# Node stage of a graph layer: rows normalised two tiles ahead and behind the key wrap, first loads and weight splits reordered

### What does this kernel compute?

```python
xn  = layernorm(x)                                  # 6250 x 256
xt  = xn @ weight                                   # rows that the graph part gathers later
qkv = (xn @ Wqkv.T + bqkv).reshape(B, N, 3, H, D)   # H = 8 heads of 32
qn  = normalize(q * scale) * (scale * temperature)
kn  = normalize(k) * scale
v1  = concat([ones, v]);  vN = v1 / N
kv_mod = einsum('bhni,bhnj,bhne->bhije', kn, kn, vN)   # summed over all nodes
kv     = einsum('bhnd,bhne->bhde', kn, vN)
x = x + graph_part(xt, src, dst) + mix_part(qn, kv, kv_mod, temperature)
x = x + experts(layernorm(x))
```

### Which lines change?

ScalarE's normalisation of a row tile moves within its step. Before, it stood near the end of step t and handled tile t + 3, just after VectorE had given that tile's scale and offset. After, it stands right behind the wrap of the keys, ahead of the copy of the queries, and handles tile t + 2, whose scale and offset came one step earlier. The prologue is reordered too: the load of the third row tile goes ahead of the loads of the query and value weights; the biases and the two index arrays are loaded by GpSimd's queue; a first square root on ScalarE stands ahead of the loop; the splits of the weights stand behind the steps of the first tiles, the graph weights last; and the transposes of the indices follow the first projections.

```diff
--- before.py
+++ after.py
@@ -228,7 +228,7 @@
         p_acc = [ps("p_acc0"), ps("p_acc1")]
         p_sum = ps("p_sum")
 
-        s_cst, s_w, s_wk, s_wqv, s_bias = sem("s_cst"), sem("s_w"), sem("s_wk"), sem("s_wqv"), sem("s_bias")
+        s_cst, s_w, s_wk, s_wqv, s_bias, s_temp = sem("s_cst"), sem("s_w"), sem("s_wk"), sem("s_wqv"), sem("s_bias"), sem("s_temp")
         s_init, s_zero = sem("s_init"), sem("s_zero")
         s_ild, s_if, s_it, s_idx_a = sem("s_ild"), sem("s_if"), sem("s_it"), sem("s_idx_a")
         s_prep, s_whi = sem("s_prep"), sem("s_whi")
@@ -280,20 +280,17 @@
                 wqkv = wqkvT.rearrange("(k p) n -> p k n", p=128)
                 sp.dma_start(w_raw[:, :, W_XT:W_XT + D], wg.rearrange("(k p) n -> p k n", p=128)).then_inc(s_w, 16)
                 sp.dma_start(w_raw[:, :, W_K:W_K + D], wqkv[:, :, D:2 * D]).then_inc(s_wk, 16)
+                sp.wait_ge(s_x[0], 16)
+                sp.dma_start(x_all[:, 2, :], x_v[:, 2, :]).then_inc(s_x[0], 16)
                 sp.dma_start(w_raw[:, :, 0:D], wqkv[:, :, 0:D]).then_inc(s_wqv, 16)
                 sp.dma_start(w_raw[:, :, D:2 * D], wqkv[:, :, 2 * D:3 * D]).then_inc(s_wqv, 16)
-                for t in (2, 3):
-                    sp.wait_ge(s_x[t % 2], 16 * (t // 2))
-                    sp.dma_start(x_all[:, t, :], x_v[:, t, :]).then_inc(s_x[t % 2], 16)
-                for n, a in enumerate((src, dst)):
-                    sp.dma_start(idx_raw[:, n, :], a.rearrange("(t p) -> t p", p=PT)).then_inc(s_ild, 16)
-                for t in (4, 5):
+                for t in (3, 4, 5):
                     sp.wait_ge(s_x[t % 2], 16 * (t // 2))
                     sp.dma_start(x_all[:, t, :], x_v[:, t, :]).then_inc(s_x[t % 2], 16)
                 for g in range(G):
                     for r in range(R):
                         sp.dma_start(temp_p[HD * r:HD * r + HD, 0, g:g + 1],
-                                     temp[R * g + r:R * g + r + 1].partition_broadcast(HD)).then_inc(s_bias, 16)
+                                     temp[R * g + r:R * g + r + 1].partition_broadcast(HD)).then_inc(s_temp, 16)
                 sp.wait_ge(s_init, 2)
 
                 def step(t, u, div):
@@ -321,7 +318,11 @@
                 pool.memset(ss[:, :, 0:H, 1:2], (EPS / SCALE) ** 2).then_inc(s_init, 1)
                 pool.memset(ss[:, :, H:2 * H, 1:2], EPS ** 2).then_inc(s_init, 1)
                 pool.memset(kv[:, :, :, 0:1], 1.0).then_inc(s_init, 1)
-                pool.wait_ge(s_bias, 16 * H)
+                for at, c0 in ((2 * D, D), (0, 0), (D, 2 * D)):
+                    pool.dma_start(b_raw[:, at:at + D], bqkv[c0:c0 + D].partition_broadcast(128)).then_inc(s_bias, 16)
+                for n, a in enumerate((src, dst)):
+                    pool.dma_start(idx_raw[:, n, :], a.rearrange("(t p) -> t p", p=PT)).then_inc(s_ild, 16)
+                pool.wait_ge(s_temp, 16 * H)
                 pool.tensor_tensor(temp_p[:, 1, :], temp_p[:, 0, :], temp_p[:, 0, :], ALU.mult).then_inc(s_bp, 1)
                 pool.tensor_scalar(temp_p[:, 2, :], temp_p[:, 0, :], 0.5, None, ALU.mult).then_inc(s_bp, 1)
 
@@ -351,10 +352,8 @@
                 act.dma_start(cst[:], consts).then_inc(s_cst, 16)
                 for n, a in enumerate((attn_r, attn_l)):
                     act.dma_start(attn[:, n, :], a.partition_broadcast(128)).then_inc(s_w, 16)
-                act.dma_start(b_raw[:, 0:D], bqkv[0:D].partition_broadcast(128)).then_inc(s_wqv, 16)
-                act.dma_start(b_raw[:, D:2 * D], bqkv[2 * D:3 * D].partition_broadcast(128)).then_inc(s_wqv, 16)
-                act.dma_start(b_raw[:, 2 * D:3 * D], bqkv[D:2 * D].partition_broadcast(128)).then_inc(s_wk, 16)
                 act.wait_ge(s_init, 6)
+                act.activation(norm[:, 0, 0:1], eps_t[:], ACT.Sqrt).then_inc(s_init, 1)
 
                 def step(t, u, div):
                     if inside(t, TILES):
@@ -367,6 +366,12 @@
                         act.wait_ge(s_kc, t + 1)
                         act.activation(qk_ext[:, u, H:2 * H, HD:KX], qk_ext[:, u, H:2 * H, 0:ND],
                                        ACT.Copy).then_inc(s_wrap, 1)
+                    if inside(t + 2, TILES):
+                        act.wait_ge(s_nmr, t + 3)
+                        wait(act, s_tp, t + 1)
+                        act.activation(xn[:, u, :], x_all[:, t + 2, :], ACT.Identity, bias=nmr[:, u:u + 1],
+                                       scale=rstd[:, u:u + 1]).then_inc(s_xn, 1)
+                    if inside(t, TILES):
                         act.wait_ge(s_qvmm, t + 1)
                         act.activation(qk_ext[:, u, 0:H, 0:HD], p_qv[0:PT, 0:D].rearrange("p (h d) -> p h d", d=HD),
                                        ACT.Copy).then_inc(s_qc, 1)
@@ -389,11 +394,6 @@
                         act.wait_ge(s_ssm, t + 1)
                         wait(act, s_rn, t - 1)
                         act.activation(norm[:, u, :], ssm[:, u, :], ACT.Sqrt).then_inc(s_norm, 1)
-                    if inside(t + 3, TILES):
-                        act.wait_ge(s_nmr, t + 4)
-                        wait(act, s_tp, t + 2)
-                        act.activation(xn[:, 1 - u, :], x_all[:, t + 3, :], ACT.Identity, bias=nmr[:, 1 - u:2 - u],
-                                       scale=rstd[:, 1 - u:2 - u]).then_inc(s_xn, 1)
                     if inside(t + 2, TILES):
                         act.wait_ge(s_tp, t + 3)
                         wait(act, s_xtmm, t + 1)
@@ -401,17 +401,18 @@
                         act.activation(xT_hi[:, u, :, :].rearrange("p k n -> p (k n)"),
                                        p_t[u][:, 0:2 * PT], ACT.Copy).then_inc(s_hi, 1)
                 step(-3, 1, lambda d, n: (d - 3) // n)
-                act.wait_ge(s_w, 48)
-                act.activation(w_hi[:, :, W_XT:W_XT + D], w_raw[:, :, W_XT:W_XT + D], ACT.Copy).then_inc(s_whi, 1)
                 step(-2, 0, lambda d, n: (d - 2) // n)
-                act.wait_ge(s_wk, 32)
+                act.wait_ge(s_wk, 16)
                 act.activation(w_hi[:, :, W_K:W_K + D], w_raw[:, :, W_K:W_K + D], ACT.Copy).then_inc(s_whi, 1)
+                step(-1, 1, lambda d, n: (d - 1) // n)
                 act.wait_ge(s_prep, 5)
                 act.activation(attn_cols(w_hi), attn_cols(w_raw), ACT.Copy).then_inc(s_whi, 1)
-                act.wait_ge(s_wqv, 64)
+                act.wait_ge(s_bias, 48)
                 act.activation(b_two[:], b_raw, ACT.Copy).then_inc(s_whi, 1)
+                act.wait_ge(s_wqv, 32)
                 act.activation(w_hi[:, :, 0:2 * D], w_raw[:, :, 0:2 * D], ACT.Copy).then_inc(s_whi, 1)
-                run(act, -1, TILES, step)
+                act.activation(w_hi[:, :, W_XT:W_XT + D], w_raw[:, :, W_XT:W_XT + D], ACT.Copy).then_inc(s_whi, 1)
+                run(act, 0, TILES, step)
                 act.wait_ge(s_kv, TILES)
                 act.wait_ge(s_bp, 2)
                 for g in range(G):
@@ -434,7 +435,7 @@
                         if last and bias:
                             at, width, first = bias
                             if first:
-                                pe.wait_ge(s_whi, 4)
+                                pe.wait_ge(s_whi, 3)
                                 pe.wait_ge(s_prep, 8)
                             pe.matmul(to[:, 0:width], ones64[:], b_two[:, at:at + width], start=False, stop=False)
                         mm = pe.matmul(to, xT[:, u, k, :], w[:, k, c0:c0 + n], start=i == 0, stop=last)
@@ -463,30 +464,32 @@
                                               ident[0:PT, 0:PT])
                         mm.then_inc(s_tp, 1)
                     if first:
-                        turn_over(4)
-                        turn_idx()
+                        turn_over(7)
                     if inside(t, TILES):
                         pe.wait_ge(s_hi, t + 1)
                         pe.wait_ge(s_lo, t + 1)
                         wait(pe, s_alr, t - 1)
                         wait(pe, s_kk, KK * (t - 1))
                         if first:
-                            pe.wait_ge(s_whi, 3)
+                            pe.wait_ge(s_whi, 2)
                             pe.wait_ge(s_prep, 7)
                         project(p_k[u][0:PT, 0:D + GH], u, W_K, D + GH, s_kmm, (2 * D, D, first))
                         if first:
-                            pe.wait_ge(s_whi, 5)
+                            pe.wait_ge(s_whi, 4)
                             pe.wait_ge(s_prep, 9)
                         wait(pe, s_qc, t)
                         wait(pe, s_v, t)
                         project(p_qv[0:PT, :], u, 0, 2 * D, s_qvmm, (0, 2 * D, False))
                         if first:
+                            pe.wait_ge(s_whi, 5)
                             pe.wait_ge(s_prep, 10)
                         project(p_t[u][0:PT, XT0:XT0 + TW], u, W_XT, TW, s_xtmm)
                         if first:
-                            pe.wait_ge(s_idx_a, 1)
+                            turn_idx()
```

(43 more changed lines are left out.)

### What did one profiled run look like?

How to read it: one execution, slowest core, us unless ns; L and a number is a source line. 1 busy time by engine, 2 the same in 40 slices (tenths; PEclk the granted TensorE clock), 3 DMA queues, 4 the chain that set the end, 5 groups by cost and what they waited for, 6 DMA issues and landing times. The chain is left out here.

```text
span 1290.3 us, 29452 instructions
## 1 busy us (share of the span) xinstructions
PE 1127.5 (87%) x9711; PEld 900.8 (70%) x9711; DVE 950.6 (74%) x2168; ACT 725.8 (56%) x1662; POOL 707.1 (55%) x708
## 2 busy tenths in 40 slices
PE   5888888888949998988989898864999998999993
PEld 4656656656637776766767676653999997998993
DVE  6777777777847987888788887763567675777763
ACT  3444444444538775656656565523666665666662
POOL 3877777777847676766767766540023131132133
PEclk9999999999969998989999998975999998999997
DMA  3212112111141111111111112313023232233200
GB/s 112 77 63 64 61 61 64 61 62 59 33 56 31 35 42 42 41 43 36 42 44 41 41 40 52 111 39 106 33 80 104 57 106 83 57 95 98 65 15 15
DMA packets 70672, 76.41 MB, mean 59 GB/s; under 512 B 30079, under 2 KB 59878, under 8 KB 70477
## 3 DMA queue, kind: packets, MB, share of 16 engines
q1 hardware_dynamic: 42904, 55.55, 14.6%
q0 software_dynamic: 26688, 18.67, 6.2%
q10 hardware_dynamic: 1008, 1.29, 0.4%
HBM read 42.22 MB, written 35.80 MB: 60 GB/s over the span
## 5 line engine op out<-in xcount | busy, mean ns | idle before, releaser
L865 ACT ACTIVATE sq<-p_sel 128x500 f32<-128x500 f32 (+1 forms) x425 | 227.2, 577 | 97.4 <-PE p_sel L944 94.6
L1338 POOL DMA_INDIRECT out<-res,token x64 | 98.7, 1542 | 312.1 <-DVE res L1511 297.5
L332 POOL TENSOR_TENSOR feat<-qk_ext 125x544 f32<-125x544 f32 x150 | 178.8, 1222 | 34.3 <-ACT qk_ext L368 34.3
L944 PE MATMUL p_sel<-q_hlT,sel 128*128 128x250 f32 x800 | 179.4, 328 | 13.0 <-ACT sq L865 12.9
L944 PEld LDWEIGHTS p_sel<-q_hlT,sel 128*128 128x128 f32 x800 | 125.4, 196 | 54.3 <-ACT sq L865 33.4
L1456 DVE TENSOR_TENSOR h_lo<-h,h_hi 128x492 fp32r<-128x492 f32 x128 | 85.0, 668 | 103.6 <-ACT h_hi L1364 99.0
L1435 PE MATMUL p_o<-w_hi,h_hi 128*123 128x256 f32 x512 | 146.6, 286 | 5.0 <-DVE h_lo L1456 4.9
L1435 PE MATMUL p_o<-w_hi,h_lo 128*123 128x256 f32 x512 | 144.3, 282 | 0.0
L1435 PE MATMUL p_o<-w_lo,h_hi 128*123 128x256 f32 x512 | 144.2, 282 | 0.0
L500 PE MATMUL p_acc<-feat,v 125*32 125x512 f32 x800 | 105.1, 597 | 30.9 <-POOL kv L339 30.9
L1360 ACT ACTIVATE h<-p_h,b_now 128x492 f32<-128x492 f32 x128 | 85.2, 666 | 77.2 <-PE p_h L1412 67.9
(11 more groups left out here) (215 smaller groups left out, 2953.0 us busy)
## 6 DMA issues: line engine op xcount, KB each, us to landing
q_all<-in_w SPq DMA_DIRECT2D x16, 1024.0 KB, 9.6
slots<-blank SPq DMA_DIRECT2D x24, 334.4 KB
slot_rows<-slots SPq DMA_DIRECT2D x16, 501.6 KB
table<-t_st SPq DMA_DIRECT2D x50, 127.0 KB
x_all<-in_x SPq DMA_DIRECT2D x50, 125.0 KB
out<-row SPq DMA_DIRECT2D x25, 250.0 KB
out<-res,token POOLq DMA_INDIRECT x64, 5.2
q_all<-in_b SPq DMA_DIRECT2D x1, 984.0 KB
```

The lines of the kernel that those rows point to most:

```text
L332: pool.tensor_tensor(products(u, h, h + 1), held_k(u, h, h + 1), shifted_k(u, h, h + 1), ALU.mult).then_inc(s_kkp, 1)
L865: act.activation(o, p_sel[k % 3][:, 0:n], ACT.Square).then_inc(s_sqd, 1)
L944: mm = pe.matmul(bank[:, c * NP:(c + 1) * NP], sel[:, (head % 2) * CH + ch, :], q_hlT[:, p, head // 2, :], start=True, stop=True)
L1338: pool.indirect_dma_start(out, bass.IndirectOffsetOnAxis(ap=token[:, (2 * p + b - 2) % 4, i:i + 1], axis=0), res[:, b, i, :], None, bounds ...
```

### What were the times without the change?

| | |
|---|---|
| time, median of 3 runs | 1290.72 us (1289.62 to 1294.18) |
| profiled execution, its own time | 1292.32 us |
| its span in the profile | 1290.3 us |
| busy share of the span: TensorE, VectorE, ScalarE, GpSimd | 87%, 74%, 56%, 55% |
| granted TensorE clock from 20 to 350 us | 1.00 of full speed |
| busy in 100 to 200 us (node stage): TensorE, VectorE, ScalarE, GpSimd | 86.86, 77.14, 47.73, 77.78 us |

### Did it help?

The kernel now needs 3.9% less time.

The kernel after takes 1241.7 us (1240.33 to 1245.56) against 1292.45 us, a ratio of 0.961 with an interval of 0.958 to 0.964.

The account below looks back on a forecast made before the run. It took TensorE to bind next, near 6.0 us a tile, after the VectorE-ScalarE loop opened. 1290.7 less 37 (80% of 45.0 us, 36, plus 1 in the prologue) gave about 1254 us, 8 chances in 10 between 1243 and 1272.

Parts of the forecast that it names:

- the loop: Node stage, VectorE and ScalarE: split waits behind normalisation for VectorE's offset, leaving a hole of 1.03 in a 6.73 beat.
- TensorE's floor: Node stage: once VectorE's hole all but closes, TensorE binds, leaving a beat near 6.0, just above VectorE's.
- TensorE's named waits: Node stage: 30.9 us for GpSimd's scaled keys and 14.1 us for the graph rows' copy; 45.0 us at most given back.
- VectorE's hole of 49.7 us: Node stage: 1.03 us before VectorE's low part, in 49 tiles; should all but close, with 5.70 of work between low parts.
- The 80%: Node stage: share of TensorE's 45.0 us counted as gain, 36 us; an earlier step hides most of the copy's 0.60 delay.
- 1 us of gain: Prologue: the table load of 1.28 us leaves the path; later loads may take as much back; 1 us counted.
- The strongest way to the other side: ScalarE's step not earlier: 0.60 lands on TensorE in 50 tiles, 30 us, 1321 us; slower by over 0.5%: 0.06.

### Why was the prediction right about the loop and too small in its size?

**The cause of the gain.** A loop between VectorE and ScalarE set the beat of the node stage, its time per tile: VectorE gave a tile's offset, ScalarE waited for it to normalise and split another tile only behind that, and VectorE stood still for 1.03 us until the split was there. The change takes the offset of the step before and puts the normalisation behind the wrap of the keys, and the beat falls from 6.79 to 5.74 us, 51.6 us over 49 tiles, of a whole gain of about 50 us (1292.45 to 1241.7 us). The prediction named this loop, and three runs show it. With the move alone on the kernel before, and its prologue kept, the time was 1244.6 us. With only the normalisation and the split swapped, the beat was 6.07 us and the time 1256.0 us, which is 36.0 of the 47 to 51 us that the move brings. With 0.62 us of needless ScalarE work put back ahead of the split, which waits for nothing of VectorE's, the beat stayed at 5.74 us.

**The step that failed: TensorE's floor, and the share counted of its waits.** The prediction said that TensorE binds next. It took TensorE's named waits, 45.0 us or 0.90 a tile, for the most that TensorE could give back, and counted 80% of them, 36 us. The stage gave back 51.6 us: the ceiling was 6.6 us too low, and the 80% took off another 9.0 us. The floor of "near 6.0" us a tile was also not what its own numbers give: 6.73 - 0.90 is 5.83 us, and 6.0 us comes out only with the 80%. With the whole 45.0 us the forecast would have been about 1245 us, inside its range of 1243 to 1272 us; the measured 1241.7 us lies just below it. The prediction had the better bound in hand: VectorE's hole of 49.7 us, with 5.70 us of VectorE's work between two low parts. It then set a floor above it that did not exist.

**What holds the new beat.** VectorE holds it, and TensorE can follow at 5.74 us. With four of the six matmuls to the graph rows left out, 0.48 us of TensorE's work a tile, the kernel took 1242.2 us, the beat stayed at 5.74 us, and TensorE stood waiting for 0.45 us a tile instead. That it is VectorE and not GpSimd is read from the waits: the two are equally busy in the kernel after (184.44 and 184.85 of the 200 us from 100 to 300 us), but GpSimd waits for VectorE and VectorE for no other engine. TensorE, too, got back nearly all of the 0.48 us as wait, so it had next to no time to spare: shortening VectorE's work alone may bring little, and no run tried it.

**Why the waits were too short a measure.** A wait is counted from the end of the instruction before it, and a matmul's end in the trace lies well behind the start of the next one when they run densely (0.28 us long, 0.12 us apart). From the transposes to the accumulation, TensorE before took 4.22 us with a named wait of 0.41, so 3.81 without it; after, with no wait, the same stretch takes 3.55 us. The timeline before:

```profile
152.18 0.43 PE L462 MATMUL p_t<-cst,xn 125*128 125x125 f32 x2 [0.25 <-ACT t_st L388]
...
152.56 0.38 PE L440 MATMUL p_k<-w_hi,xT_hi 128*125 128x260 f32 x1
...
155.59 0.28 PE L440 MATMUL p_t<-w_lo,xT_hi 128*125 128x260 f32 x1
...
155.71 0.28 PE L440 MATMUL p_t<-w_hi,xT_lo 128*125 128x260 f32 x1
...
156.40 1.07 PE L500 MATMUL p_acc<-feat,v 125*32 125x512 f32 x8 [0.41 <-POOL kv L339]
```

The timeline after:

```profile
152.38 0.43 PE L463 MATMUL p_t<-cst,xn 125*128 125x125 f32 x2
...
152.57 0.36 PE L441 MATMUL p_k<-w_hi,xT_hi 128*125 128x260 f32 x1
...
155.72 0.28 PE L441 MATMUL p_t<-w_hi,xT_lo 128*125 128x260 f32 x1
...
155.93 1.07 PE L503 MATMUL p_acc<-feat,v 125*32 125x512 f32 x8
```

Before, the accumulation starts 0.69 us behind the start of the last projection matmul (155.71 to 156.40); 0.41 us of it is called a wait. After, the distance is 0.21 us, so 0.48 us could go, not 0.41. Another 0.19 us went between the transposes and the first projection matmul (0.38 us before, 0.19 after), where TensorE's matmuls show no wait at all. Together that is the 0.26 us between 3.81 and 3.55. The Trainium skill, Perfetto Trace Analysis, Identifying the Most-Contended Engine, says that TensorE's matmul busy share is not a good measure of how close a kernel is to roofline (the engine's peak), because pipelined instructions look smaller in the trace. This trace bears out the warning and not its reason: the matmuls look longer than the time that each adds, TensorE is busy for 199.88 of the 200 us from 100 to 300 us after the change, and less work on it still shortened nothing.

**The 80%.** The share was a guess at what the copy of the graph rows, now 0.60 us further back on ScalarE, would take back. It took nothing. ScalarE's step starts earlier, as the prediction said: the copy ended 0.06 us ahead of the transposes before and ends 1.18 us ahead of them after, and TensorE's wait for it, 14.1 us before, is no longer among the waits of the mid-stage.

**The prologue.** It was counted as 1 us of gain and costs 2.95 us up to the first accumulation. The table load of 1.28 us did leave the path, but VectorE's work on the attention weights was put behind the statistics of the third row tile, whose load it awaits for 3.40 us. The seven matmuls to the first tile's queries and values also take 1.24 us longer than before, at half their later speed (see the last section), and ScalarE waits 2.50 us for them. This is read from the traces; with the move alone and the old prologue the first accumulation came at 26.85 us, 2.44 us earlier than with the new one. In total times it is not resolved, since 1244.6 us without the new prologue and 1241.7 us with it have ranges that overlap. The 1.8 us by which all behind the stage was shorter in the profiled execution stay unexplained; the part from the last accumulation on was 932.4 us with the move alone and 929.3 us with the whole change, so it varies by as much. The terms close: 37 us forecast, plus 6.6 and 9.0, less 3.95 for the prologue, plus 1.8, is 50.4 us, by which the profiled span fell.

**The strongest way to the other side**, 0.60 us a tile on TensorE by the later copy of the graph rows, did not come.

### What carries over to other kernels?

When engines wait for each other in a ring, find the one whose hole closes the ring, and set the new beat by the start-to-start work of each engine, for all of them by the same measure. Do not subtract named waits on a pipelined engine: they leave out what each stop costs around it. And a discount taken off a bound for fear of a side effect needs a row of its own: here the 80% had none, and it was the larger part of the miss. A stage that an engine enters late because one wait stands ahead of other work, as in this prologue, is cheap to spot: look at what could have run during the wait.

### Hardware behaviour that was not expected

VectorE's first instruction behind the jump back of its loop starts late. The loop holds two tiles; the products of the keys, the first work in a step, show this in the kernel after:

```profile
150.10 2.42 DVE L537 TENSOR_TENSOR feat<-p_k,qk_ext 125x2176 f32<-125x2176 f32 x1 [0.37 <-issue]
...
155.75 2.42 DVE L537 TENSOR_TENSOR feat<-p_k,qk_ext 125x2176 f32<-125x2176 f32 x1
...
161.71 2.42 DVE L537 TENSOR_TENSOR feat<-p_k,qk_ext 125x2176 f32<-125x2176 f32 x1 [0.37 <-issue]
```

The two tiles take 5.65 and 5.96 us in turn, and the idle time called issue comes 20 times, once at the start of each of the loop's 20 passes, 7.3 us in all (the kernel before shows it too, 20 times and 7.4 us). With VectorE holding the beat, this is now on the path. In the tiles behind the loop it is absent (277.58, 283.12 and 288.75 us: 5.54 and 5.63 us). That the jump causes it is read from its place and its count, and was not tried by another length of the loop; the first of the 20, 0.20 us, stands at the loop's entry, ahead of any jump back. The Trainium skill, Runtime: NRT & Kernel Launch, Instruction fetch mechanics, says that a taken branch breaks the sequential prefetch of instructions and stalls the fetch when its target is not in what is held at that moment. The trace shows a gap, and neither its mechanism nor whether that condition is met here.

In the prologue after, the seven matmuls of 512 columns to the first tile's queries and values start 0.43 us apart from the second on; those of the prologue before do so 0.23 us apart, and so do seven of the same kind from 26.84 us on after the change. After, and before:

```profile
22.04 0.63 PE L441 MATMUL p_qv<-w_hi,xT_hi 128*125 128x512 f32 x1
22.46 0.63 PE L441 MATMUL p_qv<-w_lo,xT_hi 128*125 128x512 f32 x1
...
23.98 0.38 ACT L376 ACTIVATE qk_ext<-p_qv 125x256 f32<-125x256 f32 x1 [2.50 <-PE p_qv L441]
```

```profile
18.93 0.40 PE L440 MATMUL p_qv<-w_hi,xT_hi 128*125 128x512 f32 x1
19.16 0.39 PE L440 MATMUL p_qv<-w_lo,xT_hi 128*125 128x512 f32 x1
```

512 columns in 0.43 us are 1.2 columns a nanosecond, which is the lower of the clock's two levels, 1.2 and 2.4 GHz; 0.23 us gives 2.2. The granted clock that the profile lists for these stretches is 1.00 all the same, in each 10 us up to 40 us. TensorE had stood idle for 2.27 us before the first projection of the prologue after, and had gone on without a named wait into that of the prologue before; there the slow spacing shows only in the first matmuls of 260 columns (0.21 us apart up to 16.93 us, 0.12 us apart later).
